# Layer norms split by halves of the tokens, and loads, rotation generators and condition vectors moved to other stages

**Profile.** How to read it: one execution, slowest core, us unless ns; L and a number is a source line. 1 busy time by engine, 2 the same in 40 slices (tenths; PEclk the granted TensorE clock), 3 DMA queues, 4 the chain that set the end, 5 groups by cost and what they waited for, 6 DMA issues and landing times.

```text
span 695.8 us, 8286 instructions
## 1 busy us (share of the span) xinstructions
PE 535.0 (77%) x2697; PEld 325.5 (47%) x2697; DVE 450.1 (65%) x931; ACT 307.0 (44%) x438; POOL 284.8 (41%) x654
## 2 busy tenths in 40 slices
PE   4689899999769856332259964789999984899997
PEld 4355445454335534221144744445555433576566
DVE  6484888887081799999883556688888825410013
ACT  2434677776546421012425222357676763513321
POOL 4787858878878788788202000311111100000000
PEclk9798999999999955555568967899999999799999
DMA  8000030000040100000070000000000000000001
GB/s 243 16 7 23 12 118 5 6 5 4 5 154 4 48 2 2 2 1 1 17 257 1 1 0 0 1 0 1 1 0 1 1 1 0 1 1 0 1 0 35
DMA packets 16857, 17.06 MB, mean 25 GB/s; under 512 B 12000, under 2 KB 14800, under 8 KB 16336
## 3 DMA queue, kind: packets, MB, share of 16 engines
q10 hardware_dynamic: 3552, 9.76, 4.4%
q1 hardware_dynamic: 13264, 6.78, 3.7%
HBM read 14.84 MB, written 0.59 MB: 22 GB/s over the span
## 4 chain that ended last, share of the span: by engine, by line
PE 61%; DVE 24%; ACT 7%; issue 5%; DMA 2%; ACTq 1%; DVEq 0%
PE psum L543 9%; PE psum L531 9%; PE psum L567 9%; PE psum L585 8%; PE psum L515 7%; PE psum L356 5%; PE psum L598 4%; DVE nmx L1056 4%; DVE ws L1093 3%; ACT ws L1359 2%; DVE ws L1129 2%; DVE oT L1110 2%; DVE tmp L1135 2%; PE psum L477 1%; DMA ws<-in_skew_tail 1%
## 5 line engine op out<-in xcount | busy, mean ns | idle before, releaser
L1056 DVE TENSOR_REDUCE nmx<-psum 128x1 f32<-128x512 f32 x256 | 173.7, 689 | 44.0 <-PE psum L543 41.7
L1359 ACT ACTIVATE ws<-psum 128x1024 f32<-128x1024 f32 x128 | 130.2, 1023 | 57.3 <-PE psum L515 55.6
L543 PE MATMUL psum<-km,q 128*128 128x512 f32 x256 | 114.3, 456 | 15.2 <-DVE nmx L1056 9.4
L543 PEld LDWEIGHTS psum<-km,q 128*128 128x128 f32 x256 | 49.5, 196 | 85.3 <-DVE nmx L1056 59.2
L515 PE MATMUL psum<-q,km 128*128 128x512 f32 x256 | 81.6, 403 | 5.6 <-DVE xe L1020 4.4
L1501 POOL TENSOR_SCALAR km<-k_tmp,neg_lo 128x512 fp32r<-128x512 f32 x16 | 25.1, 1567 | 134.4 <-DVE k_tmp L1036 133.7
L531 PE MATMUL psum<-ws 128*32 128x512 f32 x512 | 68.2, 604 | 9.0 <-ACT ws L1359 6.6
L356 PE MATMUL psum<-tB,WB 96*128 96x512 f32 (+1 forms) x92 | 71.9, 781 | 0.0
L567 PE MATMUL psum<-tA,WA 128*128 128x512 f32 (+1 forms) x120 | 66.3, 635 | 7.2 <-ACT G L1472 4.6
L1472 ACT ACTIVATE G<-psum 128x512 f32<-128x512 f32 (+1 forms) x60 | 35.6, 596 | 69.6 <-PE psum L356 69.6
L1513 POOL TENSOR_TENSOR inv<-prow,power 64x3 f32<-64x3 f32 x63 | 55.4, 879 | 17.7 <-DMA prow<-gv 13.2
(11 more groups left out here) (230 smaller groups left out, 880.0 us busy)
## 6 DMA issues: line engine op xcount, KB each, us to landing
ws<-in_skew_w ACTq DMA_DIRECT2D x1, 2048.0 KB, 8.1
WA<-in_wa SPq DMA_DIRECT2D x1, 1818.0 KB, 12.6
G<-in_ada ACTq DMA_DIRECT2D x3, 592.0 KB, 5.6
W<-in_w SPq DMA_DIRECT2D x1, 1440.0 KB, 16.2
ws<-in_wb SPq DMA_DIRECT2D x1, 1363.5 KB, 8.8
WA<-in_wa ACTq DMA_DIRECT2D x1, 952.0 KB, 7.5
W<-in_w ACTq DMA_DIRECT2D x2, 360.0 KB, 9.3
W<-in_wb ACTq DMA_DIRECT2D x1, 714.0 KB, 5.3
```

The source lines that it names most:

```text
L543: pe.matmul(o, q1[:, i % 2, qt * 128:(qt + 1) * 128], km[:, i % 3, c, :], start=True, stop=True).then_inc(filled[k], 1)
L1056: dve.tensor_reduce(nmx[:, g % 2, part * 4 + c:part * 4 + c + 1], o, AX.X, ALU.max, negate=True).then_inc(empty(job), 1)
L1359: act.activation(Pb[:, buf], psum[:, 2 * pr:2 * pr + 2, :], ACT.Exp, scale=float(D) ** -0.5).then_inc(empty(job), 1)
```

**Old kernel.**

| what | value |
|---|---|
| time, median of 3 runs | 705.29 us (701.09 to 707.76) |
| the profiled execution's own time | 697.56 us |
| its span | 695.8 us |
| mean granted TensorE clock | 0.875 |
| PE busy | 535.0 us (77%) |
| DVE busy | 450.1 us (65%) |
| ACT busy | 307.0 us (44%) |
| POOL busy | 284.8 us (41%) |
| chain that ended last | PE 61%, DVE 24%, ACT 7%, issue 5%, DMA 2% |

**Reference program.**

```python
c = silu(cond)                                    # one vector per batch
# layers 0 and 2 of the kernel: softmax attention over 16 heads of 9 channels
# layer 1 of the kernel: attention among the 16 heads of one token, no token mixing
def layer(x, c, w):
    sh1, sc1, g1, sh2, sc2, g2 = split(c @ w.ada + b.ada, 6)
    h = layernorm(x) * (1 + sc1) + sh1
    x = x + g1 * (attention(h @ w.qkv + b.qkv) @ w.proj + b.proj)
    h = layernorm(x) * (1 + sc2) + sh2
    return x + g2 * mlp(h)                        # 144 -> 576 -> 144; the last layer: 4 experts, top 2, gates from h @ w_gate
# between layers 1 and 2
def rotation(x, c):
    U = qr(P)                                     # 144 x 64
    R = expm(antisymmetric(c @ W + b))            # 64 x 64: the "generators" are c @ W + b
    return x + ((x @ U) @ R - x @ U) @ U.T
out = layer2(rotation(layer1(layer0(x))))
```

**Patch.** Every layer norm is done by halves: square root, reciprocal, normalisation and transposes of batch 0 go ahead, and those of batch 1 come later, inside the stage that follows (unit 0 of the attention, or after the second piece of the MLP). At the opening x is loaded in two halves, the first ahead of everything on SyncE's queue, and only the columns of the condition vectors that the first norm needs are loaded and multiplied first. The weights of the rotation generators are loaded right after, and the 8 pieces are multiplied one by one in units 1 to 4 of layer 0's attention. The rest of layer 0's condition vectors and those of layer 1 are multiplied in units 32 to 36. The 28 steps of the matrix exponential all lie in layer 1's attention (the last 4 were in its MLP). The first products of the attention wait for single masks, and use four banks in units 0 to 5. The gate logits of layer 2 come after the first hidden pieces.

```diff
+SKEW_AT = {1: [0, 1], 2: [2, 3], 3: [4, 5], 4: [6, 7]}
+HEAD_ORDER = [0, 2, 1, 3]
-PER_TILE = 4
+EXPM_SLOTS = [0, 0, 0, 5, 5, 5, 5, 4, 4]
...
-            def generators(part):
+            def generators(c, k):
                 pe.wait_ge(skew_in, 32)
-                for k in range(4):
-                    c = 4 * part + k
-                    o = claim(("skew", c), k)
-                    pe.matmul(o[0:B, :], cA[:, 3, :], skA[:, c * 512:(c + 1) * 512], start=True, stop=False)
-                for k in range(4):
-                    rows = slice(32 * k, 32 * k + 17)
-                    tail_mm(psum[0:B, k, :], cB[rows, 3, :], skB[rows, part, :]).then_inc(filled[k], 1)
+                o = claim(("skew", c), k)
+                pe.matmul(o[0:B, :], cA[:, 3, :], skA[:, c * 512:(c + 1) * 512], start=True, stop=False)
+                rows = slice(32 * (c % 4), 32 * (c % 4) + 17)
+                tail_mm(o[0:B, :], cB[rows, 3, :], skB[rows, c // 4, :]).then_inc(filled[k], 1)
...
             ada_vectors(0, 0)
-            ada_vectors(0, 1)
             pe.wait_ge(ident_in, 16)
-            to_features(0)
+            to_features(0, [0])
...
-                    k = 4 + j % 2
+                    if qt == 0:
+                        mask_ready(pe, n, i, c)
+                    k = (4, 5, 2, 3)[j] if 4 * i + qt < SCORES_AFTER else 4 + j % 2
...
+                    if u == 0:
+                        to_features(s, [1])
                     if u < T // 2:
                         value_mm(n, s, u)
-                    if n == 0 and u == 4:
-                        for half in range(2):
-                            ada_vectors(1, half)
-                    if n == 0 and u == 5:
-                        gate_vectors(1)
+                    if n == 0:
+                        for j, c in enumerate(SKEW_AT.get(u, [])):
+                            generators(c, 1 - j if u >= T // 2 else 1)
+                        if u == UNITS:
+                            ada_vectors(0, 1)
+                        if u in (UNITS + 1, UNITS + 3):
+                            gate_vectors(0, [(u - UNITS) // 2])
+                        if u in (UNITS + 2, UNITS + 4):
+                            ada_vectors(1, (u - UNITS) // 2 - 1)
...
             def normalise(half):
-                if half == 0:
-                    norms[0] += 1
-                    dve.wait_ge(rstd_done, norms[0])
-                    then(dve.reciprocal(rstd[:], dev[:]))
-                    then(dve.scalar_tensor_tensor(dev[:], rstd[:], -0.5, rstd[:], ALU.mult, ALU.mult))
-                    then(dve.tensor_tensor(dev[:], dev[:], vare[:], ALU.mult))
-                    then(dve.scalar_tensor_tensor(rstd[:], dev[:], 1.5, rstd[:], ALU.add, ALU.mult))
+                reciprocal_root(half)
...
             for n in range(NL):
...
                 mains(s + 1, n, None)
-                for half in range(B):
-                    residual(("proj", n), n, 0, half)
-                    statistics(half)
-                for half in range(B):
-                    normalise(half)
-                mains(s + 2, n, 2)
+                residual(("proj", n), n, 0, 0)
+                statistics(0)
+                residual(("proj", n), n, 0, 1)
+                normalise(0)
+                statistics(1)
+                mains(s + 2, n, 2, [0])
+                normalise(1)
+                mains(s + 2, n, 2, [1])
...
             sync:
+            sp.dma_start(x[:, 0:T // 2, :], t["x"].rearrange("(t p) c -> p t c", p=128)[:, 0:T // 2, :]).then_inc(x_in[0], 16)
...
             scalar:
-            act.dma_start(x[:], t["x"].rearrange("(t p) c -> p t c", p=128)).then_inc(x_in, 16)
-            vectors(0)
-            tail_weights(0, slice(0, PC), raw_in[0])
-            weights(0, slice(0, PC), wa_in[0])
+            act.dma_start(adaA[0][:, 0:MSA], ada_h[0][0:128, 0:MSA]).then_inc(ada_msa_in, 16)
+            act.dma_start(adaB[0][:, 0:MSA], ada_h[0][128:160, 0:MSA]).then_inc(ada_msa_in, 16)
...
+            tail_weights(0, slice(0, PC), raw_in[0])
+            weights(0, slice(0, PC), wa_in[0])
+            act.dma_start(x[:, T // 2:, :], t["x"].rearrange("(t p) c -> p t c", p=128)[:, T // 2:, :]).then_inc(x_in[1], 16)
...
+            deviations(0)
+            act.dma_start(skA, t["skew_w"]).then_inc(skew_in, 16)
+            act.dma_start(skB, t["skew_tail"]).then_inc(skew_in, 16)
```

More of the change, by code:

```diff
@@ L79 @@
 MID_BACK = 5
-PER_TILE = 4
+EXPM_SLOTS = [0, 0, 0, 5, 5, 5, 5, 4, 4]
 def expm_steps(j):
[L85 to L91, removed]
+    return list(range(sum(EXPM_SLOTS[:j]), sum(EXPM_SLOTS[:j + 1])))
 LOW_PIECES = 3
@@ L158, in build @@
         adaB = [Gf[0:32, 1184:2080], Gf[0:32, 3552:4448], ws[0:32, 7168:8064]]
-        skA = ws[:, 0:4096]
-        skB = ws[:, 4096:5120].rearrange("p (s q) -> p s q", s=2)
-        skv = [ws[32 * k:32 * k + 2, 5120:7168] for k in range(2)]
+        skA = ws[:, 4096:8192]
+        skv = [Gf[32 * k:32 * k + 2, 2368:4416] for k in range(2)]
         hk = Gf[:, 0:T * C].rearrange("p (t c) -> p t c", t=T)
@@ L253, in build @@
         skew_in = sem("skew_in")
-        x_in = sem("x_in")
+        x_in = [sem(f"x_in{b}") for b in range(B)]
+        ada_msa_in = sem("ada0_msa_in")
         sgn_in = sem("sgn_in")
@@ L319, in full, with ada_job @@
             return psum[:, k, :]
+        def ada_job(n, part):
+            return ("ada", n, part if n == 0 else 1)
         def empty(job):
@@ L328, in evacuated, with mask_ready @@
             eng.wait_ge(drained[k], n)
+        def mask_ready(eng, n, i, c):
+            unit = n // 2 * 8 + i
+            if n == 0:
+                eng.wait_ge(km_act, masks_on_act(n, unit) + HEAD_ORDER.index(c) + 1)
+            elif c < MASKS_ON_ACT[n]:
+                eng.wait_ge(km_act, masks_on_act(n, unit) + c + 1)
+            else:
+                eng.wait_ge(km_pool, masks_on_pool(n, unit) + c - MASKS_ON_ACT[n] + 1)
         def by_quarters(ap, s):
@@ L358, in ada_vectors @@
             def ada_vectors(n, part):
[L360 to L363, removed]
+                k = 6 if n == 2 or (n, part) == (0, 0) else 4
+                if n == 0 or part == 0:
+                    pe.wait_ge(*((ada_msa_in, 32) if (n, part) == (0, 0) else (ada_in[n], 48)))
+                    claim(ada_job(n, part), k)
+                o = psum[:, k, :]
                 for kind in (2 * part, 2 * part + 1):
@@ L369, in ada_vectors, with gate_vectors @@
                         last = tail_mm(o[0:m, at:at + B], adaB[n][0:17, c:c + m], cB[0:17, 3, :])
[L370 to L375, removed]
+                if n == 0 or part == 1:
+                    last.then_inc(filled[k], 1)
+            def gate_vectors(n, batches=range(B)):
+                for b in batches:
+                    k = (5, 4 + b, 6 - 2 * b)[n]
                     o = claim(("gate", n, b), k)
@@ L512, in st_mm @@
                     evacuated(pe, ("mt", n, i))
+                if i == 0 and kb == 0:
+                    pe.wait_ge(drained[2 * half + 1], uses[2 * half + 1])
                 claim(("st", n, i, kb, half), 2 * half)
@@ L568, in hidden, with logits @@
                     tail_mm(o[0:w, :], WBs[n][:, c:c + w], tB[:, b * L:(b + 1) * L]).then_inc(filled[k], 1)
-                    for step in mlp_expm(n, b, m):
-                        exponential(step)
                     if n == 1 and b == 1:
                         mid(m)
+                    if e == 0 and b == 0 and m == 1:
+                        to_features(s, [1])
+            def logits(s):
+                n = NL - 1
+                o = claim("logits", 7)
+                for tt in range(T):
+                    ready(s, tt // 4)
+                    tok = slice(tt * 128, (tt + 1) * 128)
+                    pe.matmul(o[:, tt * E:(tt + 1) * E], tA[:, tok], WAs[n][:, GC:GC + E], start=True, stop=False)
+                    last = tail_mm(o[:, tt * E:(tt + 1) * E], tB[:, tok], WBs[n][:, GC:GC + E])
+                last.then_inc(filled[7], 1)
             def back(n, e, b):
+                if n < 2:
+                    pe.wait_ge(ones_set, n + 1)
                 for m in range(1, 5):
@@ L688, in _ @@
                 if n == 0:
[L689 to L700, removed]
+                    gate_vectors(1)
+                to_features(s + 2, [0])
                 pe.wait_ge(w2_in[n], 16)
@@ L704, in _ @@
                         hidden(n, e, b, s + 2)
+                        if n == NL - 1 and e == 0 and b == 0:
+                            logits(s + 2)
                         if b == 1:
@@ L801, in _, with ada_vectors, gate_vectors @@
             then(dve.tensor_tensor(cB[:, 2, :], cB[:, 0, :], cB[:, 2, :], ALU.mult))
[L802 to L807, removed]
-                for kind in range(2):
-                    dve.tensor_scalar(mod[:, n, kind::2, 0, :], v[:, kind::2, 0, :], float(kind), None, ALU.add)
```

(123 more changed lines are left out.)

144 lines of the change are left out of this document (79 added, 65 removed).

**Forecast.** Bound by chains of short dependent steps between big stages and at the opening, and by VectorE and TensorE together in the filling units; -9.5 + 2 + 3 - 2 + 4 - 3 - 3.4 + 1 - 2 = -10 us, so 695 us, range 686 to 704.

**Effect.** Run time went up by 1.4%.

The changed kernel took 711.83 us (705.23 to 714.83, 4 runs) against 703.19 us (4 runs) of the kernel before: ratio 1.014, interval 1.0088 to 1.0192. Ten further runs, beside the last of the experiments, gave 703.55 us (698.53 to 714.87) against 702.1 us: ratio 1.0019, interval 0.9981 to 1.0058. Three of the 14 executions (714.83, 714.69 and 714.87 us) ran at mean granted clocks of 0.835 to 0.837 and over 2% above the fastest; without them the two sets have medians of 707.1 and 702.9 us. So the change is somewhere between no gain and 1.4% slower. 703.55 us lies inside the forecast range of 686 to 704, at its upper end, but the forecast gain of 10 us is not there in either set. The four executions of the first set had mean granted clocks of 0.864, 0.850, 0.837 and 0.835 for spans of 703.4, 707.2, 712.9 and 713.0 us; the profiled one is the first of them.

A forecast was written before the change was run, and what follows sets the result against it.

The forecast's parts named there:

- The opening: Up to the first maxima: smaller load 2.5, half of the vectors 3.8, gate vectors 1.4, masks and banks 2; -9.5 us.
- The generators: Eight pieces one by one in units 1 to 4 take about 14 us: +3 net there, -2 in their old places.
- part hides behind VectorE: In units 1 to 4, VectorE's work covers part of the generators' 14 us; with layer 1's vectors leaving, +3 net.
- half 1's norm: In unit 0 of layer 0's attention: the half of the norm that is put off comes back, +2 us.
- The rival: Filling units: generators at the lower clock level cost 28 us instead of 14; part of the 713 us case, slower chance 0.07.
- The side-by-side tails: Four pieces took 3.6 + 1.0 us with tails together; one by one a tail costs its main product's 0.9 us.
- The drain: End of layer 0's attention: three halves of vectors, near 2 us each, fill gaps of about 1 us; +4 us.
- the strongest way to slower: Filling generators cost 28 us instead of 14 and the drain pays every vector in full: about 713 us; slower chance 0.07.
- Layer 2's second norm: Half 1's statistics (1.6 us) and transposes leave the path to the first hidden piece; transposes return inside the MLP: -3 us.
- Between layer 0's drain and layer 1's heads: Around layer 0's MLP: the generators leave two places where they had company from VectorE's chain, giving only 2 us.
- Layer 1: Norm and MLP give 3.4 us by the halved norm and the exponential's four steps, for +1 in its attention.
- The start of layer 2: At the start of layer 2: -2 us.

The follow-up runs named there:

- the last of the experiments: The changed kernel with the two generator pieces of a unit multiplied together, both main products first, then both tails: 698.44 us, ratio 0.9928 to the kernel before.

**Why the prediction was wrong.**

The forecast was 695 us (686 to 704) with a chance of 0.62 for faster by over 1%; measured were 711.83 us in the first set and 703.55 us in ten later runs, against 703.19 and 702.1 us of the kernel before: no gain, where 10 us had been forecast.

**The main cause is that TensorE work was moved into stretches in which TensorE has little idle time.** The rotation generators in the filling (the first units of layer 0's attention pipeline) are the largest piece: with them alone put back around layer 0's MLP, and everything else of the change kept, the kernel took 688.98 us, 0.983 of the kernel before, and the filling fell from 42.55 to 26.75 us. The condition vectors in the drain (the last units) are the second: the drain went from 19.5 to 28.6 us, and to 21.0 with three of the five pieces taken out; some 3 us of this are TensorE's clock. Both together ate a gain: without the generators the first product with the values starts at 49.5 us, where the kernel before had it at 68.1.

By stages of the two profiles (+7.6 us where -10 was forecast) the sum misses 17.6 us: +5.1 in the drain, +4.9 between it and layer 1, +3.7 in layer 2's second norm and MLP, +2.0 in the filling, +0.8 in the opening, +1.9 in layer 1, +1.2 from layer 2's start to the end of its attention, and -2.0 in the middle of layer 0's attention. The filling's +2.0 is a small net of two large misses, which the run with the generators back takes apart.

Point by point:

- *The opening, forecast -9.5 us.* Measured -8.7 (first maxima at 23.8 instead of 32.5 us). The size was right, and so was its main part: the first transposes start at 11.4 instead of 17.6 us, 6.2 us for the smaller load and half of the vectors (forecast 6.3). The gate vectors' 1.4 us came too. The rest of the way to the first maxima gave 1.1 us where single masks and more banks were to give 2.
- *The generators, forecast +3 us net in the filling and -2 where they left.* The work was sized well: 14 us forecast, 15.3 us of TensorE's busy time measured. What failed is the step that "part hides behind VectorE". The stretch grew by 15.8 us, all of it. In the stretch of 26.8 us TensorE was busy for 22.6 and VectorE for 22.0, so at most 4.1 us of TensorE work could have hidden, and none did: TensorE was idle for 4.6 us with the generators. The queue runs in order, so a piece of 1.9 us delays the maxima behind it. I had set the departure of layer 1's vectors against this; but that, the masks and the four banks, less half 1's norm, make a gain of their own, 8.8 us (35.6 to 26.75; not tried apart), which is there without the generators. Where they left, they gave back 7.5 us instead of 2 (0.7 before the MLP, 6.7 after it): after the MLP TensorE, the four copies and the issue of the transfers out of them stood on the chain. So the move costs 15.8 us, plus 1.0 us in the opening and up to 3.3 us in the attention behind the filling (99.6 against 96.3 us; another execution of the changed kernel had 97.6), for 7.5 us; in the times it came to 13 us (ratio 0.983 against 1.0019). The rival, generators of 28 instead of 14 us at the lower clock level, did not come: they took 0.95 us of main product and 0.95 of tail.
- *The side-by-side tails lost.* I saw this (a tail alone costs what its main product does) and the runs confirm it: with two tails together the kernel took 698.44 us, 5.1 us less than with them one by one. The Trainium skill, "TensorE: Matmul & The Clock Gate", section "Part 3: Packing small matmuls", has matmuls in different row groups run at the same time; the trace agrees, with 0.95 us for two tails and 0.95 us for one.
- *The drain, forecast +4 us.* Measured +9.1. I had three pieces of 2 us fill gaps of about 1 us each. With those three taken out and the gate vectors left the drain took 21.0 us, so the three cost 7.6 us and the gate vectors, which I left out of this term, 1.5. Of the 7.6 us some 3 are the clock, by the durations of like pieces at either level: it was 1.00 before, 0.88 here (0.94 and 26.8 us in another execution), and 1.00 again in both kernels without the three pieces there. What is left is near the forecast 4, so the gaps were judged about right. What failed is that the term had neither the gate vectors nor a lower clock, though the strongest way to slower had named a drain that pays in full.
- *Layer 2's second norm, forecast -3 us.* Measured +0.7: -4.9 up to the first hidden piece, as the mechanism had it, and +5.6 behind it. The prediction priced half 1's transposes and forgot that the logits move along, and it left the hidden pieces as they were in a kernel whose TensorE had just done both halves' transposes and the logits (1.92 and 1.34 us for the first two). With one half the norm leaves TensorE idle and then at the lower of its two levels (1.2 GHz; a granted clock of 0.50 from 602 to 606 us), and the first pieces take 2.05 and 1.71 us. With idle TensorE filled by products that nobody reads, the two stretches fell by 0.9 and 3.0 us. In another execution of the same changed kernel the second one was 3.0 us shorter at a mean clock of 0.91 instead of 0.76.
- *Between layer 0's drain and layer 1's heads, forecast -2 us.* Measured +2.9, and +3.2 of it between the first hidden piece and the first back product of layer 0's MLP (12.6 to 15.8 us): the same effect as in layer 2. The granted clock of that stretch was 1.00 before and 0.85 after, and the first two pieces took 2.05 and 1.71 instead of 1.10 and 0.86 us; with idle TensorE filled the stretch took 13.5 us, so 2.3 us are the clock and the rest is half 1's transposes. Further, the norm of half 1 now stands ahead of the first head product, after half 0's features, instead of beside the generators; and before the MLP ScalarE copies the gate vectors before it takes the square root of half 0, which puts its table load of 1.28 us on the chain. These two are read from the chain after; neither was tried by itself.
- *Layer 1, forecast +1 in the attention and -3.4 in norm and MLP.* Measured +3.1 and -3.6. VectorE carries the attention of layer 1, and half 1's evacuation (1.9 us) and four more steps of the exponential (some 0.3 us each) went into it; VectorE's busy time there rose by 3.1 us. I had counted only the steps.
- *The start of layer 2, forecast -2 us.* Measured -1.4 up to the first maxima, and 0.4 of that lost until the first product with the values.

What stays open is the spread of the changed kernel: 698.5 to 709.0 us in eleven of its 14 runs and 714.7 to 714.9 us in three, at mean clocks of 0.835 to 0.837. These left no trace, so which stretches ran at the lower level in them is not shown, and neither is why the first set holds two of them. The kernel with the generators back has four runs only, and the experiments ran on two chips, so that all but the one with paired tails are compared with the changed kernel through the kernel before.

**What to carry to other kernels.**

Before work goes into the filling or the drain of a pipeline, compare it with TensorE's idle time in that very stretch: no more than that can hide without lengthening the stretch, and here (4.1 us idle, 15.3 us of work) not even that did. Work that is paid in full has to be set against what it cost on the chain where it was, not against its own duration. Judge the parts of a bundled change apart; here one part hid a gain of 1.7% over the kernel before. Splitting a stage so that the next one starts early also starts it on a TensorE that has been idle, so take the next stage's first durations at the lower clock level.

**What was not expected of the hardware.**

- A busy TensorE lost its upper clock level. In the drain it was busy for 27.36 of 28.56 us, and the granted clock of the stretch was 0.88; its products with the values took 1.86 instead of 1.00 us shortly after a burst of condition vectors, which are matmuls of 2 columns each, mostly weight loads. In the kernel before the same burst stands in the filling (50.8 to 55.2 us, busy throughout), and the stretch behind it:

```profile
50.80:55.20 4.40, 4.40 (x32) 4.16 (x30) 1.34 (x3) 0.00 (x0) 3.50 (x10) 0.91 0.03 7
54.80:63.40 8.60, 8.24 (x20) 4.33 (x20) 3.04 (x8) 1.01 (x2) 5.96 (x15) 0.63 0.15 40
```

  The Trainium skill, "TensorE: Matmul & The Clock Gate", section "Part 1: The HAM clock gate", lets the clock follow how busy TensorE has been; by that rule alone, and with the profile's busy time, these stretches would have kept 1.00, and they did not. The measurement decides. Without three of the five pieces in the same drain (17.63 of 21.00 us busy) the clock stayed at 1.00, in both kernels that have it so. That the burst is the cause is not shown: the kernel with the vectors out of the drain also fell to 0.50 from 38 to 44 us of its filling, with no such burst there and TensorE busy for 5.2 of the 6 us, where two executions of the changed kernel read 1.00 over the same instructions.
- The same kernel, in the same stretch with the same instructions, took 19.84 and 16.83 us in two executions, by the clock alone. A 3 us difference in one short stage of one trace says little. The filling was 42.55 us in both, and 44.30 us in a third execution with the same instructions.
- At the start of the program the clock row reads higher than TensorE ran. From 16 to 24 us of the changed kernel it is 1.00, and a pair of projection products took 2.05 us, as pairs of the same shape do where the row reads 0.50; from 40.53 us on such a pair took 1.10 us:

```profile
16.35 2.05 PE psum L626 x2
...
40.53 1.10 PE psum L626 x2
```

  So the mean clocks of the opening and of the filling's first microseconds, in both kernels, are to be checked against the durations of like products.
